# Six unread TensorE products into a spare PSUM bank, between the expert counts and the slot table

## The diff under test

A new helper issues a product of the identity with the first columns of a constant of ones, once for each width that it is given. It is called six times over with 512 columns, into bank 3, right behind the two counting products and ahead of the slot table. Nothing reads bank 3 before the experts' own products overwrite it, and no wait stands before or behind the six.

```diff
+def keep_busy(e, M, bank, *cols):
+    for n in cols:
+        e.matmul(M.ps[bank][:, 0:n], M.k("ident"), M.k("ones")[:, 0:n], start=True, stop=True)
...
         e.matmul(M.ps[1][:, n:2 * n], M.k("minus_later"), chosen, start=True, stop=True).then_inc(*L.pe.mark("counted"))
 
+        keep_busy(e, M, 3, *[T] * 6)
         per = self.PAIRS // self.GROUPS
         pairs = [(k, c) for k in range(TOP) for c in range(CHUNKS)]
         for i, (k, c) in enumerate(pairs):
```

## What the kernel has to compute

```python
x_flat = x.reshape(N, D)                       # 2048 x 128
router_logits = x_flat @ gate_w.T              # 8 experts
top_k_probs, top_k_idx = jax.lax.top_k(softmax(router_logits), 2)
top_k_probs = top_k_probs / jnp.sum(top_k_probs, axis=-1, keepdims=True)
for k in range(2):
    eid, ew = top_k_idx[:, k], top_k_probs[:, k]
    onehot = (eid[:, None] == experts[None, :])
    pos = jnp.take_along_axis(jnp.cumsum(onehot, axis=0) - 1, eid[:, None], axis=1)[:, 0]
    valid = pos < capacity                     # 320 places for each expert
    disp = zeros((E, capacity, D)).at[eid, where(valid, pos, 0)].add(where(valid, x_flat, 0))
    gate = silu(einsum('ecd,efd->ecf', disp, wi_gate))
    up = einsum('ecd,efd->ecf', disp, wi_up)
    expert_out = einsum('ecf,edf->ecd', gate * up, wo)
    out = out + where(valid, ew * expert_out[eid, pos], 0)
```

## The kernel as it stood

| what | value |
|---|---|
| median of 3 executions | 1428.22 us (1410.99 to 1433.64) |
| profiled execution, its own time | 1429.73 us |
| profiled execution, span | 1427.9 us |
| TensorE (PE) busy | 1165.1 us (82%) |
| TensorE weight loads (PEld) busy | 833.9 us (58%) |
| VectorE (DVE) busy | 680.8 us (48%) |
| ScalarE (ACT) busy | 460.2 us (32%) |
| GpSimd (POOL) busy | 501.0 us (35%) |
| mean granted TensorE clock | 0.81 of full |

### Its profile

The page is one execution under the profiler, slowest core; times in us unless marked ns, Lnnn a source line. Parts: engine busy times, 40 slices in busy tenths (PEclk is TensorE's granted clock), DMA queues, the critical chain, the costliest instruction groups (busy, mean ns, idle before and its releaser), DMA issues. The chain is left out here.

```text
span 1427.9 us, 19538 instructions
## 1 busy us (share of the span) xinstructions
PE 1165.1 (82%) x7192; PEld 833.9 (58%) x7192; DVE 680.8 (48%) x1791; ACT 460.2 (32%) x1184; POOL 501.0 (35%) x589
## 2 busy tenths in 40 slices
PE   4889999998879999667777777999685788776686
PEld 2547566674558787444444357788532665555574
DVE  0376757656443333247756534333256244454335
ACT  1066565656610322121211210332121332332332
POOL 0367584756515475013323214475300000300100
PEclk9889989888865999767767875999876567897578
DMA  8300000000011111313324101111200000011000
GB/s 334 155 1 1 1 1 1 1 1 1 1 30 26 32 51 38 89 47 89 92 58 115 45 15 30 32 50 41 73 0 1 8 8 1 1 32 31 0 16 31
DMA packets 35070, 56.48 MB, mean 40 GB/s; under 512 B 4512, under 2 KB 22944, under 8 KB 33952
## 3 DMA queue, kind: packets, MB, share of 16 engines
q1 hardware_dynamic: 29536, 43.68, 10.4%
q0 software_dynamic: 5440, 11.54, 3.0%
HBM read 24.80 MB, written 13.63 MB: 27 GB/s over the span
## 5 line engine op out<-in xcount | busy, mean ns | idle before, releaser
L438 POOL DMA_INDIRECT expert_rows<-wide,slot_index x80 | 77.9, 974 | 77.6 <-DVE wide L620 63.3
L507 PE MATMUL bank<-big,expert_gate 128*128 128x384 f32 (+1 forms) x256 | 91.7, 440 | 0.5 <-ACT big L542 0.5
L426 POOL DMA_INDIRECT big<-h_tokens,slot_index x80 | 76.5, 956 | 41.7 <-issue 23.8
L511 PE MATMUL bank<-big,expert_up 128*128 128x384 f32 (+1 forms) x256 | 91.0, 437 | 0.0
L494 PEld LDWEIGHTS bank<-expert_out,tiles 128*128 128x128 f32 x640 | 82.6, 192 | 11.5 <-DVE tiles L632 1.9
L632 DVE TENSOR_TENSOR tiles<-h,bank 128x256 f32<-128x256 f32 (+1 forms) x86 | 41.8, 486 | 91.7 <-PE bank L511 47.4
L494 PE MATMUL bank<-expert_out,tiles 128*128 128x128 f32 x640 | 83.3, 275 | 1.1 <-DVE tiles L632 1.1
L1950 PE MATMUL bank<-consts,wide 128*128 128x128 f32 x320 | 60.0, 313 | 21.4 <-DVE wide L2335 10.1
L1950 PEld LDWEIGHTS bank<-consts,wide 128*128 128x128 f32 x320 | 40.4, 157 | 56.6 <-DVE wide L2335 29.7
L2179 ACT ACTIVATE wide<-wide,small 128x512 f32<-128x512 f32 (+3 forms) x128 | 70.8, 553 | 3.6 <-DVE small L2310 3.5
L2255 POOL TENSOR_TENSOR wide<-wide,small 128x512 f32<-128x512 f32 (+3 forms) x64 | 46.0, 719 | 63.2 <-DVE small L2328 53.0
(11 more groups left out here) (493 smaller groups left out, 2663.5 us busy)
## 6 DMA issues: line engine op xcount, KB each, us to landing
wide<-tiles SPq DMA_DIRECT2D x32, 256.0 KB, 3.1
wide<-wide SPq DMA_DIRECT2D x32, 256.0 KB, 3.4
expert_rows<-consts SPq DMA_DIRECT2D x2, 2048.0 KB, 11.1
wide<-expert_rows SPq DMA_DIRECT2D x16, 256.0 KB, 4.8
params<-in_params SPq DMA_DIRECT2D x1, 3218.5 KB, 17.6
consts<-in_consts SPq DMA_DIRECT2D x1, 2557.5 KB, 10.6
expert_gate<-in_wi_gate SPq DMA_DIRECT2D x1, 2048.0 KB, 17.3
expert_up<-in_wi_up SPq DMA_DIRECT2D x1, 2048.0 KB, 16.1
```

What stands on the lines that cost most here:

```text
L426: e.indirect_dma_start(self.rows_in[x % self.IN][:, i * P:(i + 1) * P], None, M.D["h_tokens"], bass.IndirectOffsetOnAxis(self.gather_i[:, ...
L438: e.indirect_dma_start(self.buffer(M, e), bass.IndirectOffsetOnAxis(self.scatter_i[:, at:at + 1], 0), self.rows_out[x % self.OUT][:, i * P ...
L507: e.matmul(M.ps[g % 2][:, 0:hi - lo], M.expert_gate[:, x, f * P:(f + 1) * P], self.x_in[x % 2][:, lo:hi], start=True, stop=True)\
L511: e.matmul(M.ps[2 + g % 2][:, 0:hi - lo], M.expert_up[:, x, f * P:(f + 1) * P], self.x_in[x % 2][:, lo:hi], start=True, stop=True)\
```

## Measured

The kernel now needs 1.1% more time.

The changed kernel took 1440.41 us (median of 4 executions, 1432.85 to 1445.44) beside 1430.22 us of the kernel before (median of 4, 1410.99 to 1433.64): ratio 1.0109, 95% interval 1.0063 to 1.0156 (the two medians alone give 1.0071). Three later sets of twelve executions each gave 1.0031, 1.0025 and 1.0056, so the first figure was high; what is real in it is the subject of the experiments. Ratios given with an interval leave out executions that took over 1.5% longer than the fastest of their kernel in the same set; medians, ranges and means of executions count all.

What follows compares the result with a forecast made beforehand. The prediction took VectorE to bound the stretch before and into the slot table, so six products filling TensorE's wait gain only 0.1 us a layer: 1427 us, range 1408 to 1435, chance 0.95 of within 2%.

Steps and rivals of the forecast that it cites:

- the hole holds the six products: Between counting products and slot table, TensorE idles 7.95 us; six products take 5.2 us, end 2.7 us before the table, no delay.
- the clock falls soon after the table begins: Slot table: begins at full clock or loses it within its first few us; expected to fall again before the second group.
- The case in which these products held it: Table's 40-column products keep full clock: table ends 5 us earlier, weights loop could halve, about 1405 us; chance one in seven.
- 0.1 us a layer for the earlier table: Slot table: a faster first group of eight products only waits for VectorE's next in_part step, gaining 0.1 us a layer.
- the only way to a slower time that was thought of: Clock stays at half under the six: they take 10.3 us, push the table back 2.4 us in two layers, about 1433.

## Review

### Why the prediction was wrong, and where it was right

Forecast were 1427 us, within 1408 to 1435; measured 1440.41 us, and in three later sets of twelve 1436.79, 1433.0 and 1433.72 us, beside 1432.04 us (for the first two) and 1430.12 us of the kernel before.

**The main cause of the outcome.** The first ratio, 1.0109, is a real loss of about 0.3% (4.3 us in the mean of 36 executions, standard error 1.35 us) and chance on top. A loss of that size is made in the block attention layer, over 400 us behind the last product that was added: there TensorE has a wait of 1.4 to 2.0 us with no releaser in the trace, in all five profiles with the added products ahead of it and in none of four without, and then runs some us at half clock. The stretch with this wait takes 11.2 to 12.2 us in the five profiles, and 8.29 us in each of the four. The whole layer takes 99.9 us in the mean with the products and 94.7 without. The added instructions move the place of that wait in TensorE's instruction stream by their own number, 24 records with their 24 weight loads (twelve float32 products, two records each): a wait of the same kind, in the layer's scores, stands exactly 24 records earlier, after 2 of them and not after 26. With products of one column each, which do nearly no work, the wait is there, the layer takes 100.43 us, and the kernel is 1.0039 (1.0003 to 1.0075) of the kernel before. With the same number of products behind all other work the wait is not there, the layer takes 92.99 us, and the ratio is 1.0001 (0.9959 to 1.0042; this interval alone would not exclude 0.3%). So the loss comes from where the instructions stand in the stream, not from what they compute. TensorE most likely waits there for its next instructions: in all nine profiles each such wait ends 1.2 to 1.7 us after a packet of 16384 bytes of the instruction queue has landed; no run took the fetch away.

**The rest was chance.** That the first median missed the range by 5.4 us was mostly chance: the mean of the 36 later executions, 1435.72 us, lies 0.7 us outside it, and two of their three medians lie inside. The program before, run against itself twice, gave 0.9968 and 0.9976, and its single executions run from 1410.99 to 1447.51 us. Its last layer took 109.25 us in one profile and 118.37 us in another, as the granted clock stood at its upper or lower level when the same products came (2.00 or 3.67 us for one group). The 9.9 us by which the last layer differs between the first two profiles are no more than that; in the later profiles of the changed kernel it took 118.4 to 121.6 us, and whether the products make its longer form more frequent stays open.

**Right: the hole holds the six products.** The hole is TensorE's wait between the counting products and the slot table. Estimated were 5.2 us for the six, an end 2.7 us before the table can start, and no delay. Measured were 5.33 us and 2.81 us of idle time left.

**Right: the clock falls soon after the table begins.** With the table's products of 40 columns it did not last: it was at 1.00 until about 1 us into the table and at 0.50 from there, with TensorE busy in all of the next 5 us. The case in which these products held it, put at one in seven, and its 1405 us, did not come about.

**Mis-sized: 0.1 us a layer for the earlier table.** Each table took 13.16 us instead of 13.84, 0.68 us less. I had let VectorE's second step of one-hot matrices end a third of the way through three even steps, 1.9 us after their start. In the trace of the changed kernel the step after it already starts 1.13 us later (432.79 us, the second at 431.66), so TensorE hardly had to wait for the second. With the expert layers alone the gain is 1.3 us (426.94 to 425.67 us, five executions each).

**Wrong: the only way to a slower time that was thought of lay in the hole.** The prediction let the six products run late at half clock, for 1433 us. It put the effect on the rest of the program at nothing, because its code is the same, and did not ask what 48 more instructions do to the layers behind. They moved the waits in block attention, so that a new one came onto the path; with the lower clock behind it, it measured 2.9 to 3.9 us, more than the 1.3 us that the two tables gave. In the trace before, waits of "issue" of 0.7 to 0.9 us stood in block attention for all to see: TensorE waited there for nothing that the trace names.

**Wrong: the range.** It was set around a median of three executions, one of them the lowest of 101, and reached 8 us above the forecast; twelve executions of the unedited program already span 1417.82 to 1441.66 us, and the 36 later ones of the changed kernel 1424.63 to 1449.68 us.

### What to carry to other kernels

Instructions that cost nothing where they stand can still cost time hundreds of us later, by moving the places at which an engine waits with no releaser: compare these waits of both traces by their position in the engine's stream, and run two controls: the same instructions with next to no work, and the same instructions at the end. When single executions spread by 2% and the layers' spans jump by 10 us in code that nobody touched, run the unedited kernel against itself before believing a difference of 1%. A clock that is held up through a hole is worth only what the work behind the hole does before it falls again, here 0.68 us a table.

### What the runs showed of the hardware that was not expected

TensorE's waits without a releaser, 0.2 to 2.0 us each, keep a fixed place in its instruction stream: after 5787, 6042, 6169 or 6424 matmul records, in nine profiles of four programs. The Trainium skill, page "Runtime: NRT & Kernel Launch", section "Instruction fetch mechanics", says that each engine's instructions are fetched in blocks of 16 KiB in sequence while the current ones execute, and that this is mostly hidden. The trace agrees with the block size: the instruction packets that land before these waits end are 16384 bytes each. It does not bear out that the fetch is hidden here, if these waits are the fetch: the one behind the first transpose of block attention took 1.44 to 1.99 us.

Of the clock: 64 records of 40 columns with their loads kept TensorE busy for 13 us, and the granted clock fell to 0.50 (1.2 GHz) under them; 2.0 us without work, in block attention, were followed by 0.50 as well. The unedited program's first layer took 367.14, 367.25 and 376.53 us in three profiles, and its last 109.25, 110.29 and 118.37 us.
